# Routed rows from one VectorE operation, and the last scatters behind the routed statistics

## The diff under test

VectorE makes the normalized rows as (x - mean) * rstd, behind its statistics of the next tile. GpSimd's product and shift and ScalarE's scaling are gone. From turn `total` on, GpSimd issues a turn's scatter at the end of the turn in place of its beginning.

```diff
# VectorE, behind bn_stats of the routed tile
+                    if routed(t - 1, seg):
+                        mv = mv2[(r + 1) % 2]
+                        dve.wait_ge(s["rpow"], n)
+                        wait(dve, s["rt_done"], n - 1)
+                        nc.vector.tensor_scalar(xn2[:, :], k.x[:, col(n - 1), :].rearrange("p a d -> p (a d)"), mv[:, 0:1], mv[:, 1:2],
+                                                ALU.subtract, ALU.mult).then_inc(s["rxn"], 1)
# GpSimd
-                    if routed(t - 15, seg):
+                    def scatter():
                         m = n - 15
...
+                    if routed(t - 15, seg) and t < total:
+                        scatter()
...
                     if routed(t - 1, seg):
...
-                        nc.gpsimd.tensor_tensor(pr2[:, :], mv[:, 0:1], mv[:, 1:2], ALU.mult).then_inc(s["rprod"], 1)
                         nc.gpsimd.tensor_copy(k.xr[:, n - 1, MEAN:RSTD + 1], mv[:, :]).then_inc(s["rtail"], 1)
-                        pool.wait_ge(s["rprod"], n)
-                        nc.gpsimd.tensor_tensor(sh[:, :], minus[:, :], pr2[:, :], ALU.mult).then_inc(s["rshift"], 1)
...
+                    if routed(t - 15, seg) and t >= total:
+                        scatter()
# ScalarE, at the end of its turn
-                    if routed(t - 1, seg):
-                        q = (r + 1) % 2
-                        act.wait_ge(s["rshift"], n)
-                        wait(act, s["rt_done"], n - 1)
-                        nc.scalar.activation(xn2[:, :], k.x[:, col(n - 1), :].rearrange("p a d -> p (a d)"), ACT.Identity,
-                                             bias=shift2[q][:, 0:1], scale=mv2[q][:, 1:2]).then_inc(s["rxn"], 1)
```

More of the change, by code:

```diff
@@ L684, in softmax_attention @@
             mv2 = [sb(f"route_mv{i}", [P, 2]) for i in range(2)]
-            ve2, pr2 = sb("route_ve", [P, 1]), sb("route_product", [P, 1])
-            shift2 = [sb(f"route_shift{i}", [P, 1]) for i in range(2)]
+            ve2 = sb("route_ve", [P, 1])
             lg, lgb, eq, df, ex, cand, iota8, r1 = (sb("route_" + n, [P, GROUP, E]) for n in (
@@ L705, in softmax_attention @@
                  "visit_done", "max_done", "max_mid", "max_low", "exp_done", "av_done", "rden", "norm_done", "y_done", "biased", "x_done"] + [
-                 "rstats", "rmv", "rve", "rpow", "rprod", "rshift", "rtail", "rxn", "rt_done", "l_done", "lg_sb", "order",
+                 "rstats", "rmv", "rve", "rpow", "rtail", "rxn", "rt_done", "l_done", "lg_sb", "order",
                  "ex_out", "ranks", "rk_sb", "scattered", "totals"] * route + ["ctx_in"] * cross + ["mask_in", "mb"] * masked
@@ L993, in body @@
                     if routed(t - 1, seg):
-                        mv, sh = mv2[(r + 1) % 2], shift2[(r + 1) % 2]
+                        mv = mv2[(r + 1) % 2]
                         pool.wait_ge(s["rmv"], n)
```

## What the kernel has to compute

```python
x = x + _L1_xattn_ref(_layernorm(x), ctx_1024, ctx_1024, mask, ...)   # 16 heads, masked softmax
x = x + _L1_ffn_ref(_layernorm(x), router_w, router_b, w1, w2)
# inside _L1_ffn_ref, x being the normalized rows:
logits = x @ router_w + router_b
route = softmax(logits); max_prob = max(route); max_ind = argmax(route)   # one of 8 experts
...
a, g = split(x @ w1[e]);  y = silu(a) * g @ w2[e]     # kept in rows with max_ind == e
out = out * max_prob
```

## The kernel as it stood

| | before |
|---|---|
| median of 3 runs | 1551.34 us (1551.04 to 1557.59) |
| the profiled execution's own time | 1562.28 us |
| its span | 1560.3 us |
| PE, DVE, ACT, POOL busy, share of the span | 90%, 73%, 65%, 60% |
| POOL busy, 1100 to 1200 us | 86.60 of 100.00 us |
| DVE busy, 1100 to 1200 us | 74.53 of 100.00 us |
| PE busy, 1100 to 1200 us | 86.03 of 100.00 us |
| first and last scatter (L983) start | 1044.2 and 1336.2 us |

### Its profile

One profiled execution on the slowest core, in us unless ns is written; L12 is line 12 of the kernel. 1 busy time (PEld: TensorE's weight loads), 2 busy tenths in 40 slices (PEclk: granted clock), 3 DMA queues, 4 the chain that ended last, 5 costly groups with the idle time before them and its releaser, 6 DMA issues. The chain is left out here.

```text
span 1560.3 us, 71977 instructions
## 1 busy us (share of the span) xinstructions
PE 1402.8 (90%) x26267; PEld 1116.5 (72%) x26268; DVE 1138.4 (73%) x3609; ACT 1020.0 (65%) x2827; POOL 929.9 (60%) x2279
## 2 busy tenths in 40 slices
PE   5999699999979999999999998888888885599997
PEld 3777488888844444458888886677767774599997
DVE  5888488888868787768988896677777775344443
ACT  6999387777757787878777785566666664123332
POOL 3554577776623343347776775678888886344443
PEclk9999699999999999999999999999999997799999
DMA  7993000000000000000000001011111110477774
GB/s 200 392 398 136 10 21 21 21 21 21 21 2 0 0 0 0 0 1 4 4 4 5 4 10 26 25 31 39 39 36 39 39 38 27 151 224 229 231 223 145
DMA packets 85358, 110.70 MB, mean 71 GB/s; under 512 B 33682, under 2 KB 62501, under 8 KB 85102
## 3 DMA queue, kind: packets, MB, share of 16 engines
q1 hardware_dynamic: 80494, 98.01, 20.1%
q0 software_dynamic: 4320, 8.53, 1.5%
q10 hardware_dynamic: 288, 0.50, 0.1%
HBM read 63.34 MB, written 44.12 MB: 69 GB/s over the span
## 5 line engine op out<-in xcount | busy, mean ns | idle before, releaser
L828 DVE TENSOR_REDUCE sx_mx<-sx_ps_s 128x8 f32<-128x512 f32 x384 | 253.8, 692 | 118.0 <-PE sx_ps_s L1173 111.5
L1034 ACT ACTIVATE sx_pt<-sx_ps_s 128x512 f32<-128x512 f32 x384 | 228.9, 598 | 160.7 <-PE sx_ps_s L1173 136.6
L858 DVE RECIPROCAL sx_rden<-sx_ps_o 128x128 f32<-128x128 f32 x192 | 183.3, 955 | 17.7 <-PE sx_ps_o L1225 16.7
L989 POOL TENSOR_TENSOR sx_km<-sx_kt,const_sb 128x128 f32<-128x128 f32 x384 | 146.1, 402 | 74.7 <-ACT sx_kt L1058 34.4
L1434 PE MATMUL sx_ps_s<-w1t,ffn_xdt 128*128 128x512 f32 x384 | 176.6, 596 | 0.0
L443 POOL TENSOR_SCALAR sx_xn<-x_sb,sx_ln_mv,sx_ln_r 128x128 f32<-128x128 f32 x192 | 153.9, 801 | 34.1 <-POOL sx_ln_r L1013 33.9
L1067 ACT ACTIVATE sx_qm<-sx_ps_j,sx_qb,const_sb 128x128 f32<-128x128 f32 x384 | 155.7, 465 | 0.0
L1081 ACT ACTIVATE sx_xct<-sx_ps_m 128x256 f32<-128x256 f32 (+3 forms) x203 | 96.2, 474 | 72.0 <-PE sx_ps_m L1245 55.6
L1156 PE MATMUL sx_ps_s<-sx_km,sx_qm 32*128 32x128 f32 x3072 | 141.6, 299 | 0.0
L1220 PE MATMUL sx_ps_o<-sx_pt,sx_vz 128*32 128x64 f32 x6144 | 125.8, 220 | 3.8 <-issue 2.8
L1225 PE MATMUL sx_ps_o<-sx_pt,const_sb 128*32 128x128 f32 x3072 | 125.2, 274 | 1.4 <-issue 1.0
(11 more groups left out here) (252 smaller groups left out, 3835.3 us busy)
## 6 DMA issues: line engine op xcount, KB each, us to landing
exp_w1b<-in_L_ffn_w_dram SPq DMA_DIRECT2D x71, 512.0 KB, 3.9
x_sorted<-no_row SPq DMA_DIRECT2D x1, 34320.0 KB, 95.4
sx_cn<-in_ctx_dram SPq DMA_DIRECT2D x128, 64.0 KB, 2.1
exp_xg<-x_sorted SPq DMA_DIRECT2D x71, 66.0 KB
sx_mi<-in_mask_BxSxS_ik_dram SPq DMA_DIRECT2D x128, 32.0 KB
out_dram<-exp_y,exp_token POOLq DMA_INDIRECT x71, 4.3
x_sorted<-x_sb,place POOLq DMA_INDIRECT x64, 2.4
x_sb<-in_x_dram SPq DMA_DIRECT2D x1, 512.0 KB, 5.4
```

The costliest lines, as they stand in the source:

```text
L828: nc.vector.tensor_reduce(mx[:, 2 * hf:2 * hf + 2, 0:4], ps_s[:, 2 * hf:2 * hf + 2, 0:256].rearrange("p j (c x) -> p j c x", x=S), axis=AX ...
L858: nc.vector.reciprocal(rden[:, :], ps_o[:, P:2 * P]).then_inc(s["rden"], 1)
L989: last = nc.gpsimd.tensor_tensor(km[(r + 1) % RING][:, b, :, :], kt[:, b, :].unsqueeze(1).broadcast_to([P, NPQ, S]), kmask.unsqueeze(2).br ...
L1034: nc.scalar.activation(pt[r % 2][:, 2 * hf:2 * hf + 2, :, :, :].rearrange("p j b h q -> p j (b h q)"), ps_s[:, 2 * hf:2 * hf + 2, 256:512] ...
```

## Timing with the edit

New time over old: 1.0035, so close to no change.

| | before | after |
|---|---|---|
| median of 20 runs each, on the same chips | 1554.63 us (1550.20 to 1560.06) | 1560.86 us (1555.40 to 1566.28) |
| ratio, formed within the rounds | | 1.0035, 95% interval 1.0023 to 1.0048 |
| the profiled execution's own time; its span | 1562.28; 1560.3 us | 1564.01; 1561.9 us |
| DVE, ACT, POOL busy, whole span | 1138.4, 1020.0, 929.9 us | 1153.4, 988.4, 919.8 us |
| first scatter to last scatter, start to start | 292.05 us | 294.64 us |

The kernel became slower by 0.35%: 0.0035 x 1554.63 = 5.4 us, 3.6 to 7.5 us by the interval. Single executions of one kernel spread over 10 us, so the spans of two profiled executions do not carry the difference. The stretch of the scatters does better: it grew by 2.6 us.

A forecast was written before the change was run, and what follows sets the result against it. The prediction took the third attention segment's loop through TensorE, VectorE and ScalarE as the bound, with GpSimd beside it nearly as long. Its terms, 1.2 - 1.5 - 1.0 = -1.3 us, gave 1550 us, range 1543 to 1556 us.

The forecast's parts named there:

- A GpSimd with room wins back 1.5 us: Scatter stretch of the third attention segment: GpSimd with less work stops sometimes holding up the loop, 1.5 us gained.
- VectorE's operation comes out by 0.15 us in 8 turns: 1.2 us: Turns that write the places: VectorE's added operation is only partly hidden, 1.2 us lost; in ordinary turns it is hidden.
- The tail gives 1.0 us: Tail after the third attention segment: statistics blocks lose product and shift, late scatters move behind the last statistics, about 1 us gained.
- The slower way that was named: 24 route-arithmetic turns: VectorE's operation takes GpSimd's time or waits for its power, 8.4 us, 1560 us; slower by over 0.5%: 0.09.

## Looking back

### Why the prediction was wrong

The forecast was 1550 us, no change within 0.5%, in a range of 1543 to 1556. Measured were 1560.86 us and a ratio of 1.0035: a loss within that 0.5%, but a real one, and outside the range. Of the 10.9 us between 1550 and 1560.86, 3.3 lie in the starting point: the forecast was counted from a median of 3 runs, 1551.34 us, and 20 runs gave 1554.63. The gain of 1.3 us that was forecast did not come, and the other 6.2 are the loss by the medians, 5.4 by the ratio.

**The main cause.** GpSimd, relieved of about 0.5 us a turn, runs its bias addition and its scatter earlier against the other engines. The bias addition then overtakes VectorE's mask operation (in 12 turns with scatters in place of 4) and can hold it (beyond 0.33 us in 8 turns in place of 3), so the scores end later and the scatter is issued just ahead of their end. Where it is, TensorE's signal that the scores are done comes late, and ScalarE's exponentials and VectorE's max start up to 0.55 us behind the scores in place of 0.04. That happened in 9 of the 45 turns with scatters, in place of 3. With GpSimd's two small operations put back as work that nobody reads, and VectorE's new operation left where it is, the loss was gone (ratio 0.9997, 0.9979 to 1.0014; one late turn). Taking the two out of the kernel before, with VectorE's program untouched, made it slower by 0.23% (1.0023, 1.0006 to 1.0040; 7 late turns). With the bias addition moved well ahead of the mask operation, and no work added, the loss was gone as well (0.9989, 0.9974 to 1.0004; no turn late by the full 0.5 us). With other work of about its length in the scatter's place, 8 mask operations were held and no exponential was late.

**"A GpSimd with room wins back 1.5 us."** This is the step that failed. GpSimd did get room: its wait before the key masks went from 3.4 to 10.7 us in one stretch of 160 us. But nobody was waiting for GpSimd there, and what it does at its new times costs others. Counted in one execution of each kernel, late exponentials rose from 1.8 to 5.0 us over the turns with scatters, and the time that the mask operations took beyond 0.26 us each from 1.6 to 2.4 us over the whole segment: 4.0 us more where 1.5 us less was forecast. The prediction took an engine beside the loop as one that can only help when it gets faster, and did not ask what its earlier operations would meet.

**"VectorE's operation comes out by 0.15 us in 8 turns: 1.2 us."** Mis-sized. It took 0.33 us, but in the six turns with scatters in which VectorE writes the places its max started no later after the scores than in any undisturbed turn. With this operation kept and GpSimd's work put back the ratio was 0.9997. That run also has what ScalarE and the tail gain, so it shows no net cost, within an interval of about 3 us either way.

**"The tail gives 1.0 us."** About right in size: the scatters of the last 16 tiles took 22.24 us in place of 23.02, so 0.78 us. Which part of the change gives it is not shown. With product and shift put back and only the late scatters moved they took 22.14 us, and with product and shift out and the scatters where they were 22.43, in one execution each.

**The slower way that was named,** 1560 us, has nearly the measured time by coincidence, with another mechanism: VectorE's operation in 24 turns with route arithmetic (the program has some in 4 turns of each 8, so in 32). The run that kept this operation and put GpSimd's two back speaks against it, since it lost nothing (0.9997).

The sum as the traces have it is 3.2 (late starts) + 0.8 (held mask operations) - 0.8 (tail) = 3.2 us, and the stretch from the first to the last scatter grew by 2.6 us, of 5.4 us measured (3.6 to 7.5). The rest was not located; each figure is from one execution, and irregular turns differ between executions. Why a turn trips is partly seen: 5 of the 9 late turns follow the turn of a group of 8 that has the rank matmuls (by which TensorE ranks the rows within their experts). That such a turn brings the small delay that the smaller margin no longer takes is likely, but no run changed it.

### What to carry to other kernels

Before taking work off an engine that runs beside the loop, look at what its later operations will meet when they come earlier: here a margin of 0.56 us between two engines' operations went to 0.27 us, and that cost 0.35%, where the same work put back cost nothing that could be seen. An operation that disturbs others, as this scatter's issue or a large GpSimd addition, is best put where the order holds it away from what they wait for: with the bias addition ahead of the routed statistics, and as little work on GpSimd, the kernel took 1556.92 us (0.9989 of the kernel before, 0.9974 to 1.0004), so the loss was gone, with no gain clear of the noise. Idle time gained on an engine that no one waits for is not a term of the sum.

### What the runs showed of the hardware

- A scatter that GpSimd issues just ahead of the end of the scores delays the start of both engines that wait for them. Issued 0.15 us after the start of the last row of score matmuls, it made ScalarE's exponentials and VectorE's max start 0.55 us after that row's end in place of 0.04; issued at about the row's end, 0.20 us. With two powers of a constant column in the scatter's place the gap was 0.04 us in every turn.
- What comes late is TensorE's signal. The trace of the changed kernel also records when a semaphore rises: the one that these matmuls raise rose 0.23 us after the start of the last matmul in undisturbed turns and 0.73 to 0.75 us after it in the 9 late ones, and ScalarE started 0.02 us behind it in both. In these 9 turns the scatter had started 0.07 us after the start of the last matmul. Where the scatter had started 0.20 us after it (3 turns), the signal came at 0.39 us. No other signal of TensorE came more than 0.15 us late in the turns with scatters. Why the issue delays it is not shown.
- VectorE's mask operation (128x256 from int32 to bf16) took 0.36 to 0.55 us in place of 0.26 in the 8 turns after the change in which GpSimd's 128x128 addition had started first and ran on into it, and ended 0.15 us after that addition. Where the addition was over by then, or nearly so, it took 0.26 to 0.29.
